# Graph attention, two layers: half of the prob transposes moved from TensorE to VectorE blocks and a bounce through DRAM, transpose and O two slots behind S and V

## The chip, the cores and the metric

The kernel runs on one core of one Trainium2 chip. The metric is the device time of one execution in microseconds (us).

## The reference

Two graph attention layers follow each other on 32 graphs of 256 nodes with 256 features, all in float32. For each graph and layer:

```python
Q, K, V = x @ Wq, x @ Wk, x @ Wv
sc = einsum('bld,bmd->blm', Q, K) / sqrt(256)
sc = where(adj == 0, -inf, sc); sc = where(all_inf, 0.0, sc)
w = softmax(sc, axis=-1)
y = x + einsum('blm,bmd->bld', w, V) @ Wo + bo
x = layer_norm(y, gamma, beta)
```

The output is x after the second layer; both layers use the same adj.

## The kernel before

The weights are multiplied together once: A = Wk Wq^T and C = Wv Wo. So a graph needs h = A x^T, then S = x h (scores) and V = x C (values already multiplied with Wo), then O = prob V. Every float32 operand of such a product is cut into a high part (written by ScalarE in the type fp32r) and a low part (what is left, one subtraction), and every product is three matmuls: low by high, high by low, high by high. Tiles named `_hi` and `_lo` are these parts.

One graph in one layer is an **item**; there are 64, in the order of `item_order`: from item 8 on two of one layer and two of the other alternate. Each engine has its own program, written out by hand, of 64 **slots**. In slot k of TensorE stand: `project_next` (h for a later item; `project_pair` makes half of h for two items at once, 6 matmuls of 512 columns), `transpose4` (four 128x128 transposes of `prob` of item k-1 into bank `ps_pt`), `scores_and_values` (12 matmuls of 512 columns into `ps_sv`, S and V side by side), and the product O of item k-1 (12 matmuls of 256 columns into `ps_o` or `ps_xt`).

The other engines in the same slot:

- ScalarE: high parts of h and of the transposed prob (`pt_hi`), squares of y of item k-2, high part of a later x (`xt_hi`), then for each of two halves the exponential (`prob`) and the high part of V (`v_hi`), then `normal` of item k-2.
- VectorE: `residual` (y from O of item k-2) with two small operations `neg_mean`, low parts of h (`hc_lo`) and of the transposed prob (`pt_lo`), a mask, and for each half a `RECIPROCAL` of one column and the masking with the row maximum; then `centred`, `v_lo`, and for the first layer `STREAM_TRANSPOSE` of `x_mid` (transpose inside 32x32 blocks) into `blocks`.
- GpSimd: adds beta (`x_mid` or `x_out`), `var_eps` and `rstd` (two tiny operations), `xt_lo`, `x_bias`.
- SyncE issues all DMAs from one queue, in program order.

The second layer needs x transposed. For 26 graphs (`TURNED`) VectorE's `blocks` are written to a DRAM tensor `bounce` and read back by four DMAs in block-transposed order into `xt_mid`; for 6 graphs (items in `UNTURNED`) TensorE transposes `x_mid` (`transpose_mid`, into `ps_xt`). The engines order their work by semaphores alone; each waits in program order, so a wait holds up all that is behind it on that engine.

Of the kernel before, what the change touches and what calls it, by code (L numbers as in the profile page):

```python
# [43 lines left out]
class Item:  # L44


    def __init__(self, layer, n, b, n2, n8, b4, round, mask, turned, b2, due, out_due):
        self.layer, self.n, self.b = layer, n, b
        self.turned, self.b2, self.due, self.out_due = turned, b2, due, out_due
        self.n2, self.n8, self.b4, self.round = n2, n8, b4, round  # L50
        self.mask = mask


def item_order(graphs):


    order = [(0, b) for b in range(6)] + [(1, 0), (1, 1)]
    for b in range(6, graphs, 2):
        order += [(0, b), (0, b + 1), (1, b - 4), (1, b - 3)]
    return order + [(1, b) for b in range(graphs - 4, graphs)]  # L60


def gnn_two_layers(nc, x, x_t, adj, weights, out):
# [7 lines left out]
    PAIRED = range(8, 60)  # L71
    BORROWED = range(60, 62)
    QUADS, QUAD = 4, 32
    TURNED = range(4, B - 2)
    IN_PLACE = range(6, 58)
    UNTURNED = [k for k, (layer, b) in enumerate(ORDER) if layer == 1 and b not in TURNED]
# [3 lines left out]
    def item(k):  # L80

        if not 0 <= k < ITEMS:
# [3 lines left out]
                    round=b // 4, mask=b % 8,  # L86
                    turned=b in TURNED, b2=(b - TURNED.start) % 2,
                    due=((b - TURNED.start) // 2 + 1) * DMA,
                    out_due=b // 2 * DMA)
# [37 lines left out]
    with ExitStack() as ctx:  # L127
# [13 lines left out]
        d_eps = sb("d_eps", [P, LC])  # L141
# [15 lines left out]
        x_mid = [sb(f"x_mid{i}", [P, LC, D]) for i in range(4)]  # L157
# [3 lines left out]
        bounce = [nc.dram_tensor(f"bounce{i}", [QUADS, QUAD, QUADS, P], F32, kind="Internal").ap() for i in range(2)]  # L161
# [828 lines left out]
```

## Time and profile before

| | |
|---|---|
| median of 3 runs | 414.23 us (414.2 to 414.76) |
| profiled execution, its own time | 412.87 us |
| its span | 410.8 us |
| TensorE busy | 401.0 us (98%) |
| VectorE, ScalarE, GpSimd busy | 344.7, 323.8, 295.5 us (84, 79, 72%) |
| data moved | 50.60 MB |

The span runs from the first to the last instruction in the profile; the execution's own time holds 2.07 us more around it. The median of the runs is 1.36 us above the profiled execution. A busy share is the time in which an engine has an instruction in work; on TensorE instructions overlap, so what one costs is the distance from its start to the start of the next.

### The profile page before, as it was taken

How to read it: one execution, taken by the hardware profiler on the slowest of the kernel's cores; microseconds unless marked ns; L12 is line 12 of the kernel's file. 1: busy time of each engine (PE TensorE's matmuls, PEld its weight loads, DVE VectorE, ACT ScalarE, POOL GpSimd, SP SyncE). 2: the span in 40 equal slices, each digit the busy share in tenths (PEclk: the TensorE clock that was granted, in tenths of full speed). 3: DMA queues.
4: the chain of work that ended last, by engine and by line, in shares of the span. 5: the costliest groups of instructions: out<-in, count | busy, mean ns of one | idle time of the engine just before them, and what ended most of it. 6: DMA issues, size and time to landing. Idle time of an engine off the chain costs nothing.

```text
span 410.8 us, 8250 instructions
## 1 busy us (share of the span) xinstructions
PE 401.0 (98%) x2330; PEld 350.6 (85%) x2330; DVE 344.7 (84%) x1166; ACT 323.8 (79%) x963; POOL 295.5 (72%) x319
## 2 busy tenths in 40 slices
PE   8999999999999999999999999999999999999992
PEld 7998988888888888888888888888888888889982
DVE  1478988988898898889889888888989888897987
ACT  3467878887897888888788888878888888787774
POOL 0636666687787868878786886878688687766654
PEclk9999999999999999999999999999999999999999
DMA  7974111623536053453615245261533612030012
GB/s 245 326 248 130 51 53 50 195 83 106 186 103 204 29 167 120 127 178 103 204 43 179 89 127 181 97 191 59 159 113 106 203 60 96 28 103 27 26 40 90
DMA packets 56652, 50.60 MB, mean 123 GB/s; under 512 B 4384, under 2 KB 53280, under 8 KB 56608
## 3 DMA queue, kind: packets, MB, share of 16 engines
q1 hardware_dynamic: 56608, 50.09, 38.8%
q8 instruction: 19, 0.31, 0.3%
q14 instruction: 25, 0.20, 0.2%
HBM read 34.87 MB, written 15.20 MB: 122 GB/s over the span
## 4 chain that ended last, share of the span: by engine, by line
PE 93%; DVE 3%; ACT 1%; issue 1%; POOL 0%; POOLq 0%; DVEq 0%
PE ps_sv L487 41%; PE ps_h L429 18%; PE ps_o L378 12%; PE ps_xt L378 9%; PE ps_pt L362 6%; PE ps_h L378 3%; DVE centred L724 1%; PE ps_xt L411 1%; PE ps_sv L460 1%; DVE y L761 1%; DVE v_lo L705 1%; ACT square L601 1%; PE ps_xt L362 1%; PE ps_sv L401 0%; PE ps_o L401 0%
## 5 line engine op out<-in xcount | busy, mean ns | idle before, releaser
L487 PE MATMUL ps_sv<-hc_hi,xt_lo 128*128 128x512 f32 x252 | 104.4, 414 | 0.0
L644 ACT ACTIVATE prob<-ps_sv,neg_max 128x256 f32<-128x256 f32 x128 | 60.8, 475 | 49.6 <-DVE neg_max L749 49.4
L487 PE MATMUL ps_sv<-hc_hi,xt_hi 128*128 128x512 f32 x252 | 98.8, 392 | 0.0
L487 PE MATMUL ps_sv<-hc_lo,xt_hi 128*128 128x512 f32 x252 | 98.2, 390 | 0.0
L909 POOL TENSOR_TENSOR x_out<-normal,beta 128x512 f32<-128x512 f32 x30 | 38.6, 1288 | 34.5 <-ACT normal L611 34.5
L611 ACT ACTIVATE normal<-centred,rstd 128x256 f32<-128x256 f32 x124 | 56.6, 507 | 3.7 <-issue 2.9
L487 PEld LDWEIGHTS ps_sv<-hc_hi,xt_hi 128*128 128x128 f32 x252 | 47.3, 188 | 10.9
L705 DVE TENSOR_TENSOR v_lo<-ps_sv,v_hi 128x512 fp32r<-128x512 f32 x64 | 44.2, 690 | 14.1 <-ACT v_hi L651 14.0
L487 PEld LDWEIGHTS ps_sv<-hc_lo,xt_hi 128*128 128x128 f32 x252 | 47.6, 189 | 8.1
L487 PEld LDWEIGHTS ps_sv<-hc_hi,xt_lo 128*128 128x128 f32 x252 | 47.4, 188 | 7.7
L749 DVE CUSTOM_DVE_ANT_0 ps_sv<-ps_sv,mask 128x256 f32<-128x256 f32 x128 | 53.1, 416 | 0.0
L883 POOL TENSOR_TENSOR xt_lo<-xt_in,xt_hi 128x512 fp32r<-128x512 f32 x31 | 40.7, 1313 | 16.5 <-ACT xt_hi L591 16.1
L904 POOL TENSOR_TENSOR x_mid<-normal,beta 128x512 f32<-128x512 f32 x32 | 41.1, 1286 | 15.5 <-ACT normal L611 11.3
L575 ACT ACTIVATE hc_hi<-ps_h 128x512 fp32r<-128x512 f32 x62 | 37.0, 596 | 15.2 <-PE ps_h L429 12.3
L928 POOL TENSOR_TENSOR rstd<-var_eps,minus_half 128x2 f32<-128x2 f32 x64 | 45.3, 708 | 5.0
L651 ACT ACTIVATE v_hi<-ps_sv 128x256 fp32r<-128x256 f32 x128 | 48.2, 376 | 0.0
L705 DVE TENSOR_TENSOR hc_lo<-ps_h,hc_hi 128x512 fp32r<-128x512 f32 x62 | 42.5, 686 | 4.8 <-ACT hc_hi L575 4.7
L745 DVE RECIPROCAL row_inv<-row_sum 128x1 f32<-128x1 f32 x126 | 20.3, 161 | 29.4 <-PE ps_sv L487 27.1
L926 POOL TENSOR_TENSOR var_eps<-square_sum,d_eps 128x2 f32<-128x2 f32 x64 | 16.6, 259 | 38.5 <-ACT square L601 37.4
L705 DVE TENSOR_TENSOR pt_lo<-ps_pt,pt_hi 128x512 fp32r<-128x512 f32 x63 | 42.9, 681 | 0.6 <-ACT pt_hi L575 0.6
L378 PE MATMUL ps_o<-v_lo,pt_hi 128*128 128x256 f32 x148 | 41.9, 283 | 0.0
L378 PE MATMUL ps_o<-v_hi,pt_hi 128*128 128x256 f32 x148 | 41.8, 283 | 0.0
(137 smaller groups left out, 1161.4 us busy)
## 6 DMA issues: line engine op xcount, KB each, us to landing
xt_in<-in_x_t_dram SPq DMA_DIRECT2D x32, 256.0 KB, 3.0
adj_in<-in_adj_dram SPq DMA_DIRECT2D x32, 256.0 KB, 5.3
x_in<-in_x_dram SPq DMA_DIRECT2D x32, 256.0 KB, 5.1
out_dram<-x_out SPq DMA_DIRECT2D x30, 256.0 KB, 3.3
bounce<-blocks SPq DMA_DIRECT2D x26, 256.0 KB, 2.1
xt_mid<-bounce SPq DMA_DIRECT2D x104, 64.0 KB, 2.0
w_WqT<-in_L_WqT_dram SPq DMA_DIRECT2D x2, 256.0 KB, 4.4
w_WkT<-in_L_WkT_dram SPq DMA_DIRECT2D x2, 256.0 KB, 4.9
```

The source lines that it names most:

```text
L378: last = nc.tensor.matmul(dst, h[:, f, rows], g[:, f, :], start=(i == 0), stop=(i == len(terms) - 1))
L429: last = nc.tensor.matmul(ps_h[:], a[it.layer][:, f, rows], xt[:, first:first + 2, f, :], start=(i == 0), stop=(i == len(terms) - 1))
L487: last = nc.tensor.matmul(ps_sv[it.n2][:, c, :, :], u[:, f, rows], h_and_c(w, k, f), start=(i == 0), stop=(i == len(terms) - 1))
L611: last = nc.scalar.activation(normal[it.n2][:, c, :], centred[it.n2][:, c, :], ACT.Identity, scale=rstd[it.n2][:, c:c + 1])
L644: last = nc.scalar.activation(prob[:, c, :], ps_sv[it.n2][:, c, 0, :], ACT.Exp, scale=-1.0, bias=neg_max[it.n2][:, c:c + 1], accum_out=row ...
L651: last = nc.scalar.activation(v_hi[it.n2][:, c, :], ps_sv[it.n2][:, c, 1, :], ACT.Copy)
L705: nc.vector.tensor_tensor(dst, src, hi.bitcast(F32), ALU.subtract).then_inc(done, 1)
L749: nc.vector.tensor_tensor_reduce(out=ps_sv[it.n2][:, c, 0, :], in0=ps_sv[it.n2][:, c, 0, :], in1=mask[it.mask][:, c, :], scale=1.0, scalar ...
L883: nc.gpsimd.tensor_tensor(xt_lo[it.n8][:], xt_in[it.b4][:], xt_hi[it.n8][:].bitcast(F32), ALU.subtract).then_inc(xt_lo_done, 1)
L904: nc.gpsimd.tensor_tensor(x_mid[it.b4][:], normal[it.n2][:], per_row(beta[0]), ALU.add).then_inc(mid_done, 1)
L909: nc.gpsimd.tensor_tensor(x_out[it.b4 % 2][:], normal[it.n2][:], per_row(beta[1]), ALU.add).then_inc(out_done, 1)
L928: nc.gpsimd.tensor_tensor(rstd[it.n2][:], var_eps[it.n2][:], minus_half[:], ALU.pow).then_inc(rstd_done, 1)
```

## The change

- `prob` has two buffers, `v_hi`, `v_lo` and `x_bias` have three. The transpose of prob and the product O of item j stand in slot j+2 (before: j+1), y in slot j+3, beta and the 32x32 blocks of `x_mid` one or two slots later. From item 59 on (`EXTRA`) the distance is one slot again, so slot 60 holds two transposes and two O products. `item_order` puts 8 graphs of the first layer ahead instead of 6.
- For the 25 items in `BY_BLOCKS` (8, 10, ... 56) TensorE doesn't transpose. In slot k VectorE turns the 32x32 blocks of prob (`p_blocks`), SyncE writes them to a DRAM tensor `p_bounce` and reads them back by four DMAs into `p_mid` (two former weight tiles); in slot k+2 ScalarE makes `pt_hi` from `p_mid` and GpSimd (before: VectorE) `pt_lo`.
- `x_mid` of all 32 graphs goes through `bounce`; `transpose_mid` is gone.
- `var_eps` moves from GpSimd to VectorE, as two operations of one column (`variance`). The two `RECIPROCAL`s of a slot become one (`invert`). y stays in PSUM for items 0 to 56 (before: 6 to 57).
- In ScalarE's slot `normal` stands near the start instead of at the end.

```diff
+    def turn_slot(j):
+        return j + 2 if j < EXTRA else j + 1
+    def y_slot(j):
+        return turn_slot(j) + 1
...
-    TURNED = range(4, B - 2)
-    IN_PLACE = range(6, 58)
+    IN_PLACE = range(0, 57)
+    EXTRA = 59
+    BY_BLOCKS = [k for k in range(8, 58) if k % 2 == 0]
...
# SyncE, slot k
+                for mid in mid_blocks(k):
+                    sp.wait_ge(blocks_done, mid.b + 1)
...
+                    sp.dma_start(bounce_in[mid.b4], blocks[mid.b2][:]).then_inc(bounced[mid.b4], DMA)
+                if by_blocks(it):
+                    r = rank(it)
+                    sp.wait_ge(p_blocks_done, r + 1)
+                    if r >= 2:
+                        sp.wait_ge(p_lo_done, r - 1)
+                    sp.dma_start(p_bounce_in[r % 2], p_blocks[:]).then_inc(p_bounced[r % 2], DMA)
...
+                if by_blocks(it):
+                    r = rank(it)
+                    sp.wait_ge(p_bounced[r % 2], (r // 2 + 1) * DMA)
+                    for b in range(QUADS):
+                        sp.dma_start(quads(p_mid[r % 2])[b * QUAD:(b + 1) * QUAD], p_bounce_out[r % 2][b]
+                                     ).then_inc(p_loaded[r % 2], DMA)
...
# TensorE
+            def average(it):
+                pt_ready(it)
+                wait_items(pe, v_lo_done, it)
+                o_bank_free(it)
+                product(o_bank(it.n), *pt_of(it), v_hi[it.n3], v_lo[it.n3]).then_inc(o_psum, 1)
...
# ScalarE
+            def high_half_of_pt(it):
+                if by_blocks(it):
+                    act.wait_ge(p_loaded[rank(it) % 2], (rank(it) // 2 + 1) * DMA * QUADS)
+                    wait_items(act, o_psum, it, lag=1)
+                    nc.scalar.activation(by_block(pt_hi), of_blocks_2(p_mid[rank(it) % 2]),
+                                         ACT.Copy).then_inc(pt_hi_done, 1)
+                    return
...
# VectorE
+            def blocks_of_prob(it):
+                wait_items(dve, prob_done, it)
+                if rank(it) > 0:
+                    dve.wait_ge(p_bounced[(rank(it) - 1) % 2], ((rank(it) - 1) // 2 + 1) * DMA)
+                turn_blocks(p_blocks, prob[it.n2]).then_inc(p_blocks_done, 1)
...
# GpSimd
+            def low_half_of_pt(it):
+                wait_items(pool, pt_hi_done, it)
+                nc.gpsimd.tensor_tensor(by_block(pt_lo), of_blocks_2(p_mid[rank(it) % 2]), by_block(pt_hi).bitcast(F32),
+                                        ALU.subtract).then_inc(p_lo_done, 1)
```

How this moves instructions is shown at three places. The first is TensorE where an O product ends and a slot of the middle of the program begins. Before, every slot has the transpose ahead of S and V:

```order
L429 MATMUL ps_h<-xt_lo,a_hi 128x512
L429 MATMUL ps_h<-xt_hi,a_hi 128x512
L362 MATMUL ps_pt<-ident,prob 128x128 x4
L487 MATMUL ps_sv<-hc_hi,xt_lo 128x512
L487 MATMUL ps_sv<-hc_lo,xt_hi 128x512
```

Of the changed kernel an even slot, from the end of O (into `ps_o` or `ps_xt`) to the first half of h; L475 is the product O, L527 is `project_pair`:

```order
L475 MATMUL ps_xt<-v_hi,pt_lo 128x256
L475 MATMUL ps_xt<-v_lo,pt_hi 128x256
L475 MATMUL ps_xt<-v_hi,pt_hi 128x256
L527 MATMUL ps_h<-xt_hi,a_lo 128x512
L527 MATMUL ps_h<-xt_lo,a_hi 128x512
```

and where an odd slot begins:

```order
L475 MATMUL ps_o<-v_hi,pt_hi 128x256
L459 MATMUL ps_pt<-ident,prob 128x128 x4
L527 MATMUL ps_h<-xt_hi,a_lo 128x512
L527 MATMUL ps_h<-xt_lo,a_hi 128x512
```

The transpose has left the even slots of the middle and stands at the head of the odd ones. The second place is VectorE, from the masking to the next slot. Before:

```order
L745 RECIPROCAL row_inv<-row_sum 128x1
L749 ISA ps_sv,neg_max<-ps_sv,mask 128x256
L749 ISA neg_max 128x1
L724 SCALAR_TENSOR_TENSOR centred<-ps_xt,neg_mean,gamma 128x256 x2
L705 TENSOR_TENSOR v_lo<-ps_sv,v_hi 128x512
L816 STREAM_TRANSPOSE blocks<-x_mid 128x4x4x32
L761 SCALAR_TENSOR_TENSOR ps_o,y_sum<-ps_o,row_inv,x_bias 128x256 x2
L771 TENSOR_SCALAR neg_mean<-y_sum 128x1 x2
L705 TENSOR_TENSOR hc_lo<-ps_h,hc_hi 128x512
L705 TENSOR_TENSOR pt_lo<-ps_pt,pt_hi 128x512
```

and now, the end of an even slot and the start of the odd one behind it:

```order
L852 TENSOR_SCALAR var_eps<-square_sum 128x1 x2
L886 ISA ps_sv,neg_max<-ps_sv,mask 128x256
L886 ISA neg_max 128x1
L863 SCALAR_TENSOR_TENSOR centred<-ps_xt,neg_mean,gamma 128x256 x2
L958 STREAM_TRANSPOSE p_blocks<-prob 128x4x4x32
L835 TENSOR_TENSOR v_lo<-ps_sv,v_hi 128x512
L900 SCALAR_TENSOR_TENSOR ps_o,y_sum<-ps_o,row_inv,x_bias 128x256 x2
L910 TENSOR_SCALAR neg_mean<-y_sum 128x1 x2
L880 RECIPROCAL row_inv<-row_sum 128x2
L835 TENSOR_TENSOR pt_lo<-ps_pt,pt_hi 128x512
L958 STREAM_TRANSPOSE blocks<-w_WvT 128x4x4x32
```

The blocks of prob stand ahead of `v_lo`, those of `x_mid` (now in a former weight tile, `w_WvT`) at the head of the slot. The third place is SyncE's queue over four slots of the middle. Before:

```order
L334 DMA bounce0<-blocks0 128x512
L341 DMA xt_mid0<-bounce0 32x4x128 x4
L279 DMA xt_in2<-in_x_t_dram 128x2x256
L334 DMA bounce1<-blocks1 128x512
L341 DMA xt_mid1<-bounce1 32x4x128 x4
L279 DMA xt_in3<-in_x_t_dram 128x2x256
L337 DMA out_dram<-x_out0 128x2x256
L279 DMA x_in2<-in_x_dram 128x2x256
L279 DMA adj_in2<-in_adj_dram 128x2x256
```

and now (L422 and L438 are the write and the reads of the bounce of prob; `w_Wo1` and `w_WvT1` are `p_mid`):

```order
L422 DMA p_bounce1<-p_blocks 128x512
L432 DMA xt_mid1<-bounce3 32x4x128 x4
L438 DMA w_Wo1<-p_bounce1 32x4x128 x4
L360 DMA xt_in3<-in_x_t_dram 128x2x256
L416 DMA bounce0<-blocks0 128x512
L360 DMA x_in2<-in_x_dram 128x2x256
L360 DMA adj_in2<-in_adj_dram 128x2x256
L416 DMA bounce1<-blocks1 128x512
L422 DMA p_bounce0<-p_blocks 128x512
L426 DMA out_dram<-x_out0 128x2x256
L438 DMA w_WvT1<-p_bounce0 32x4x128 x4
```

In every second p bounce the four reads of `xt_mid` stand between the write and the reads, in the other the store of an output.

## Rows read from the trace of the kernel before

**Rows 1.** The page: the span and the busy time of each engine.

```profile
span 410.8 us, 8250 instructions
PE 401.0 (98%) x2330; PEld 350.6 (85%) x2330; DVE 344.7 (84%) x1166; ACT 323.8 (79%) x963; POOL 295.5 (72%) x319
```

**Rows 2.** Windows, four slots: length, busy PE, PEld, DVE, ACT, POOL, clock, DMA share, GB/s.

```profile
169.70:193.77 24.07, 24.07 (x138) 20.83 (x138) 20.95 (x75) 20.09 (x61) 19.04 (x21) 1.00 0.44 132
```

**Rows 3.** Timeline of TensorE around a transpose: start us, us, line, operation.

```profile
181.00 0.39 PE L429 MATMUL ps_h<-xt_hi,a_hi 128*128 128x512 f32 x1
181.23 0.60 PE L362 MATMUL ps_pt<-ident,prob 128*128 128x128 f32 x4
...
181.90 0.40 PE L487 MATMUL ps_sv<-hc_lo,xt_hi 128*128 128x512 f32 x1
```

**Rows 4.** Timeline of TensorE in a slot with transpose_mid.

```profile
39.15 0.60 PE L362 MATMUL ps_pt<-ident,prob 128*128 128x128 f32 x4
...
40.26 0.39 PE L487 MATMUL ps_sv<-hc_lo,xt_hi 128*128 128x512 f32 x1
```

**Rows 5.** Groups by line on TensorE, VectorE, GpSimd: count, busy us, mean ns, idle.

```profile
L362 PE MATMUL ps_xt<-ident,x_mid 128*128 128x128 f32 x24 | 3.6, 273 | 0.0
...
L705 DVE TENSOR_TENSOR pt_lo<-ps_pt,pt_hi 128x512 fp32r<-128x512 f32 x63 | 42.9, 681 | 0.6 <-ACT pt_hi L575 0.6
L816 DVE STREAM_TRANSPOSE blocks<-x_mid 128x512 f32<-128x512 f32 x26 | 18.2, 701 | 0.0
...
L880 POOL TENSOR_TENSOR xt_lo<-xt_mid,xt_hi 128x512 fp32r<-128x512 f32 x26 | 33.6, 1293 | 0.0
L926 POOL TENSOR_TENSOR var_eps<-square_sum,d_eps 128x2 f32<-128x2 f32 x64 | 16.6, 259 | 38.5 <-ACT square L601 37.4
```

**Rows 6.** Timeline of all engines around a slot's end.

```profile
184.44 0.28 PE L378 MATMUL ps_o<-v_hi,pt_lo 128*128 128x256 f32 x1
184.72 0.41 DVE L749 CUSTOM_DVE_ANT_0 ps_sv<-ps_sv,mask 128x256 f32<-128x256 f32 x1
185.05 0.87 DVE L724 SCALAR_TENSOR_TENSOR centred<-ps_xt,neg_mean,gamma 128x256 f32<-128x256 f32 x2
...
185.69 0.37 ACT L651 ACTIVATE v_hi<-ps_sv 128x256 fp32r<-128x256 f32 x1
...
185.87 0.41 PE L429 MATMUL ps_h<-xt_hi,a_lo 128*128 128x512 f32 x1
...
186.70 0.70 DVE L816 STREAM_TRANSPOSE blocks<-x_mid 128x512 f32<-128x512 f32 x1
...
187.47 0.60 ACT L575 ACTIVATE hc_hi<-ps_h 128x512 fp32r<-128x512 f32 x1
...
188.28 0.21 DVE L771 TENSOR_SCALAR neg_mean<-y_sum 128x1 f32<-128x1 f32 x2
```

**Rows 7.** The DMA queue's timeline: one bounce.

```profile
187.43 0.34 SPq L334 DMA_DIRECT2D bounce<-blocks  x1
189.46 1.75 SPq L341 DMA_DIRECT2D xt_mid<-bounce  x4
```

**Rows 8.** Time to landing of the bounce's write (first row) and its reads (second).

```profile
DMA to landing us min/median/max: 2.0/2.1/3.6
...
DMA to landing us min/median/max: 1.8/2.0/2.9
```

**Rows 9.** Timeline of ScalarE near the start.

```profile
24.77 0.63 ACT L591 ACTIVATE xt_hi<-xt_in 128x512 fp32r<-128x512 f32 x1 [1.17 <-DMA xt_in<-in_x_t_dram]
```

**Rows 10.** Timeline of VectorE and GpSimd in the last 6 us.

```profile
405.03 1.67 DVE L724 SCALAR_TENSOR_TENSOR centred<-y,neg_mean,gamma 128x256 f32<-128x256 f32 x4
405.09 0.98 POOL L928 TENSOR_TENSOR rstd<-var_eps,minus_half 128x2 f32<-128x2 f32 x1
...
406.44 0.81 POOL L928 TENSOR_TENSOR rstd<-var_eps,minus_half 128x2 f32<-128x2 f32 x1
...
407.42 0.87 DVE L735 SCALAR_TENSOR_TENSOR normal<-centred,rstd,beta 128x256 f32<-128x256 f32 x2
```

More of the change, by code:

```diff
@@ L244, in of_blocks, with of_blocks_2, quads, pt_of @@
             return tile[:].rearrange("p a (c f j) -> p c f a j", c=LC, f=DC, j=QUAD)
+        def of_blocks_2(tile):
+            return quads(tile).rearrange("p a (c f j) -> p c f a j", c=LC, f=DC, j=QUAD)
+        def quads(tile):
+            return tile[:].rearrange("p c (h e) -> p (c h) e", e=P)
+        def pt_of(it):
+            return (extra_pt_hi, extra_pt_lo) if it.n == EXTRA else (pt_hi, pt_lo)
+        def pt_bank(it):
+            return ps_h if it.n == EXTRA else ps_pt
         def h_bank(k):
@@ L340, in slot @@
+                for done in at(beta_slot, k):
+                    if done.layer == 1:
+                        sp.wait_ge(out_done, done.b + 1)
+                        sp.dma_start(out_rows[done.b], x_out[done.b2][:]).then_inc(stored[done.b2], DMA)
+                for mid in mid_read(k):
+                    sp.wait_ge(bounced[mid.b4], mid.round * DMA + DMA)
+                    if mid.b >= 2:
+                        wait_items(sp, xt_lo_done, item(POS[1, mid.b - 2]))
                     for b in range(QUADS):
-                        sp.dma_start(xt_mid[mid.b2][b * QUAD:(b + 1) * QUAD], bounce_out[mid.b2][b]
+                        sp.dma_start(xt_mid[mid.b2][b * QUAD:(b + 1) * QUAD], bounce_out[mid.b4][b]
@@ L505, in slot @@
             def slot(k):
-                it, before = item(k), item(k - 1)
+                it = item(k)
+                for old in turned(k):
+                    if (k == old.n + 2 or old.n == EXTRA) and not by_blocks(old):
+                        turn(old)
                 project_next(k)
@@ L509, in slot @@
                     combine_weights(1, 0)
[L510 to L512 removed]
+                for old in turned(k):
+                    if k == old.n + 1 and old.n != EXTRA:
+                        turn(old)
                 if k == 3:
                     combine_weights(1, 1)
[L515 to L517 removed]
                 if k > 0:
@@ L621, in slot @@
             def slot(k):
-                it, before, old, added = (item(k + d) for d in (0, -1, -2, -4))
+                it = item(k)
                 for n in next_x(k):
@@ L714, in low_half_of_pt, with variance @@
             def low_half_of_pt(it):
-                low_half(it, pt_hi_done, pt_lo[:], ps_pt[:], pt_hi[:], pt_lo_done)
+                hi, lo = pt_of(it)
+                low_half(it, pt_hi_done, lo[:], pt_bank(it)[:], hi[:], pt_lo_done)
+            def variance(it):
+                wait_items(dve, square_done, it)
+                for c in range(LC):
+                    last = nc.vector.tensor_scalar(var_eps[it.n2][:, c:c + 1], square_sum[it.n2][:, c:c + 1], D * EPS,
+                                                   None, ALU.add)
+                last.then_inc(var_done, 1)
             def centre(it, k):
@@ L837, in _ @@
             residual(prior, LAST - 1)
-            for c in range(LC):
-                last = nc.vector.reciprocal(row_inv[end.n2][:, c:c + 1], row_sum[end.n2][:, c:c + 1])
-            last.then_inc(inv_done, 1)
+            invert(end)
             wait_items(dve, square_done, end, lag=2)
```

417 lines of the change are left out of this document (224 added, 193 removed).

## The prediction

> **What bounds the kernel now.** I read the page first. TensorE is busy for 401.0 of the 410.8 us of the span, VectorE for 344.7, ScalarE for 323.8, GpSimd for 295.5 [rows 1]. A share over the whole program can hide stages, so next comes a window of four slots in the middle, where the pattern of items repeats (two of the first layer, two of the second). It takes 24.07 us, and TensorE is in work for all 24.07 us of it, VectorE for 20.95, ScalarE for 20.09, GpSimd for 19.04; the granted clock is 1.00, so TensorE runs at 2.4 GHz throughout [rows 2]. Third, the timeline of TensorE: one matmul starts where the one before has left room, with no gap at the transposes or at the slot's ends [rows 3, 6]. So what leaves TensorE's program comes off the time, as long as the other engines bring their tiles in time.
>
> **What TensorE loses.** The matmul ahead of a transpose starts at 181.00 and the transpose at 181.23, so a step of these matmuls is 0.23 us. From the start of the four transposes (181.23) to the second matmul of S and V (181.90) are 0.67 us, in which one such step is held; the transposes cost 0.67 - 0.23 = 0.44 us [rows 3]. Their duration of 0.60 us is more than that, since they overlap with what follows. 25 items lose them: 25 x 0.44 = 11.0 us. The transposes of x_mid: where both kinds stand, the same stretch is 40.26 - 39.15 = 1.11 us instead of 0.67, so these cost 0.44 us too [rows 4]; there are 24 matmuls, that is 6 turns [rows 5], or 2.6 us. All other TensorE work stays: O moves one slot later in 59 items, and slot 60 makes up for it with two products. Together TensorE loses 13.6 us. Four middle slots become 24.07 - 2 x 0.44 = 23.19 us, an even slot about 5.58 and an odd one 6.02.
>
> **What the others get, per four slots.** VectorE: two `pt_lo` of 0.68 leave, two block transposes of 0.70 come [rows 5], and four times two small operations for `var_eps`, by the pair of equal form 0.21 us each [rows 6]: 20.95 - 1.36 + 1.40 + 0.84 = 21.83 us busy of 23.19. I give nothing for the dropped reciprocals. GpSimd: four `var_eps` of 0.26 leave, two low halves of the block form, 1.29 each, come [rows 5]: 19.04 - 1.04 + 2.58 = 20.6. ScalarE: the same number of instructions, about 20.1. All are below 23.19, VectorE by 1.36 us only. At least 3.12 us of VectorE's 24.07 are idle now, so more than half of its waits have to go. I think they do: the wait before masking stands where VectorE is early and TensorE late, and it shrinks by what VectorE has more to do; and `centred` plus the blocks of prob (0.87 and 0.70) now lie over the time in which ScalarE makes prob and `v_hi`, 185.05 to 186.06 [rows 6].
>
> **The new chain, prob to O.** Let O of slot k start at 184.44, as in the trace. Masking of the second half starts at 184.72, `v_hi` behind the exponential at 185.69, `centred` ends at 185.92 [rows 6]. The blocks of prob then take 0.70 and end at 186.62. SyncE writes; the reads of a bounce are issued 189.46 - 187.43 = 2.03 us behind its write, four of them in 1.75 us, so the last at 1.3 us [rows 7], and it lands 2.0 us later [rows 8]: 186.65 + 2.03 + 1.3 + 2.0 = 192.0, or 7.55 us after O began. Slot k+2 begins 1.43 us (185.87 - 184.44) and one odd slot, 6.02, after that point: 7.45. There ScalarE first has xt_hi and `normal`. Now it has the same two between `v_hi` and `hc_hi`, which starts 187.47 - 185.87 = 1.60 us into the slot [rows 6]. So the data is there 1.5 us before ScalarE asks. The high half (about 0.6, as hc_hi) and GpSimd's low half (1.29) with 0.1 of signals end 3.6 us into the slot. O begins at 5.58 - 1.43 = 4.15. Another 0.5 us are spare, 2.0 in all. The four reads of xt_mid that SyncE has between write and reads in every second bounce take 1.75 us of the 2.03 it would wait anyway, and are free; the store of an output in the others needs `add_beta` of GpSimd, which by the sum of its work is done before 5.9 us into the slot, when the write is issued. The three other DMAs behind the reads come late by up to 4 us, but are needed four slots on. GpSimd's low half stands behind xt_lo, which can start when ScalarE's first instruction is done and ends about 2 us into the slot, before `pt_hi` is there.
>
> **Start and end.** Near the start ScalarE waits until 24.77 for a load of xt_in [rows 9]. The first transpose and O now stand one slot later, so TensorE comes to slot 2 some 1.9 us (0.44 + 1.43) earlier and could wait for that load instead, at most these 1.9 us. The low half of that tile is needed for h in slot 3, some 4 us after the load; I take 0. At the end `var_eps` of item 62 now stands on VectorE behind `centred`. Now `rstd` of item 62 starts at 405.09, beside `centred`, and `rstd` of item 63 at 406.44 [rows 10]. In the new order `centred` of item 62 is done at 405.03 + 0.84, its `var_eps` at 406.1, that of item 63, behind the second `centred`, at 407.1; `rstd` of item 63 runs to 407.9 instead of 407.25. The last output comes 0.7 us later.
>
> **The sum.** 11.0 + 2.6 - 0.7 - 0 = 12.9 us. Against the profiled execution, 412.87, that gives 400.0, with a span near 397.9. The median of the runs is 1.36 us above that execution, so for the median I forecast 414.23 - 12.9 = 401.3 us.
>
> **Rivals.**
>
> 1. *The bounce of prob is late.* For it speaks that the two legs landed in up to 3.6 and 2.9 us, 1.5 and 0.9 above their medians [rows 8], and that 31 more bounces of 0.5 MB load the queue; against it, that the queue's share was 0.44 only [rows 2]. With both legs at their longest each time the data comes 2.4 us later, 0.4 more than is spare: 25 x 0.4 = 10 us back, 411.3 us. From 2.5 us later on (12.9 / 25 = 0.52 above the spare) the kernel would be slower. The Trainium skill (DMA: Bandwidth & Descriptors, Latency and other measured facts) has HBM access at 0.2 us on average and 2 us at high load; by an estimate from that page both legs could be 1.8 us longer, which would be 1.6 us per item beyond the spare and 441 us. The landing rows of this trace stay below that.
> 2. *VectorE becomes the bound, the case on the other side.* Its waits stay as they are: 21.83 + 3.12 = 24.95 us for four slots, 0.88 more than before, in 12 such stretches 10.6 us; less 2.6, plus 0.7: 422.9 us. For it speaks that in-order waits on ScalarE can't all be filled, and that VectorE has the least room. Against it, that most of the waits are for TensorE's scores. It decides on VectorE's idle time per four slots: up to 1.36 us costs nothing, from 2.40 us the kernel is slower than before.
> 3. *TensorE isn't the bound that it seems.* Its weight loads are in work for 85% only [rows 1]. If that 15% were room that the removed transposes merely widen, the gain would be nothing and the end's 0.7 us would remain: 414.9 us. The distances between starts in [rows 3] speak against it, as there is no gap. The Trainium skill (Perfetto Trace Analysis, Identifying the Most-Contended Engine) says that matmul busy time is a bad measure of how near TensorE is to its limit, and to take the weight loads' share; that would point to this rival.
>
> **Chances and range.** The forecast has 0.76, with its own range 399.3 to 404.5 (0 to 1.9 us at the start, some tenths per four slots for late tiles, or nothing lost at the end). Rival 1 in part or in full has 0.11, of it 0.03 beyond the point of no gain; rival 2 has 0.10, half of it between the two limits of idle time, half slower; rival 3 has 0.03. The range of 8 in 10 reaches toward rival 1: 399 to 409. A measurement of this kernel can tell about 0.2% (0.8 us) from no change. Faster 0.89, same 0.03, slower 0.08.
>
> **What would show it.** Right: TensorE in work for all of a four-slot window of 23.2 us; the first matmul of h straight behind O in even slots; no row in which O or ScalarE's high half waits for the bounce; VectorE idle for under 1.4 us in that window; 2.6 us won where the transposes of x_mid stood; the `rstd` of the last two items 0.7 us or so later, counted from the last O, than before. Wrong: waits of `ps_o` or `ps_xt` on GpSimd's `pt_lo` (rival 1 if ScalarE waits for a DMA ahead of it, else GpSimd's own order); S and V waiting for `hc_lo` or `v_lo` (rival 2); a window of 23.2 us in the middle but more than 2 us lost before slot 10 or after slot 57. The weakest steps are the idle time of VectorE, for which there is no row of the new order, and the landing times under more traffic.

## The result

The changed kernel takes 408.99 us in the median of four runs (408.34 to 409.64), against 414.22 us before (413.14 to 414.76): the ratio is 0.9877, interval 0.9849 to 0.9906. The gain is 5.2 us, and 12.9 were forecast. The time is just inside the range of 399 to 409, whose upper end had been put there for rival 1; most of what filled it was something else, so that is luck. The size of the gain is not what the steps gave. The profiled execution took 409.53 us with a span of 407.7, so the span fell by 3.1 us where the forecast had 12.9: 9.8 us have to be found.

### What came as forecast

The page of the kernel after, span and busy times [rows 1]:

```profile
span 407.7 us, 8347 instructions
PE 389.1 (95%) x2206; PEld 339.8 (83%) x2206; DVE 343.9 (84%) x1229; ACT 318.2 (78%) x963; POOL 321.3 (79%) x286
```

TensorE has 11.9 us less work, but its share fell from 98 to 95%: it now waits. A window like that of [rows 2], four slots of the middle (it begins in the O of slot 27 and is as long as from S and V of slot 28, at 185.62, to that of slot 32, at 208.66):

```profile
183.73:206.77 23.04, 23.04 (x130) 20.14 (x129) 20.61 (x77) 19.79 (x62) 20.76 (x19) 1.00 0.59 183
```

The steady state is as forecast and a little better: 23.04 us instead of 24.07, where 23.19 was forecast, TensorE in work for all of it. VectorE has 20.61, not 21.83, and idles for 2.43 us without holding anybody up, so its idle time did not have to fall to 1.36. More than half of that difference is the term for the dropped reciprocals, which I had put at nothing: eight took 1.3 us in the window before, four take 0.6 now. TensorE around the start of a slot whose item needs no turn, and of the next, which has one [rows 3]:

```profile
195.63 0.28 PE L475 MATMUL ps_xt<-v_hi,pt_hi 128*128 128x256 f32 x1
195.75 0.40 PE L527 MATMUL ps_h<-xt_hi,a_lo 128*128 128x512 f32 x1
...
197.14 0.39 PE L585 MATMUL ps_sv<-hc_hi,xt_lo 128*128 128x512 f32 x1
...
201.29 0.60 PE L459 MATMUL ps_pt<-ident,prob 128*128 128x128 f32 x4
201.65 0.48 PE L527 MATMUL ps_h<-xt_hi,a_lo 128*128 128x512 f32 x1
```

h starts straight behind O at 195.75. S and V follow at 197.14 and, a turn later, at 203.12 behind 201.29: slots are 5.54 us without a turn and 5.98 with one. The difference is the 0.44 us of the forecast; both are 0.04 shorter than I put them. In this window nothing waits for the bounce of prob.

### Where the 9.8 us are

From the starts of S and V, slot by slot, I take what each stretch has above the pattern of 5.54 and 5.98 us (in the first slots: above the same stretch in a kernel without the stall, below):

| stretch | us | above its pattern | TensorE waits for |
|---|---|---|---|
| slot 2 to 3 | 9.54 | 1.95 | pt_lo and hc_hi, behind a late xt_in |
| slot 7 to 8 | 7.36 | 1.30 | xt_lo of a turned x |
| inside slot 9 | 4.62 | 0.70 | hc_lo |
| slots 11 to 13 | 13.33 | 1.81 | pt_lo by GpSimd, hc_lo, the end of S and V |
| slots 22, 24, 52, 54 | 25.19 | 1.27 | pt_lo by GpSimd in three of them, below |
| slot 57 to 58 | 9.51 | 3.97 | xt_lo of graph 29, then the clock |
| slot 58 to 59 | 6.35 | 0.37 | clock, S and V |

They sum to 11.4 us. Steps that came out better than forecast give 2.4 of it back: 0.15 us in each of twelve four-slot stretches (23.04 instead of 23.19) and 0.6 at the end. That leaves 9.0 of the 9.8 us.

The waits of TensorE, longest first in total (engine, tile, releaser, us, times, longest):

```profile
PE ps_h L527 <- POOL xt_lo L1036: 2.4, 1, 2.4
PE ps_h L527 <- DVE hc_lo L835: 2.2, 2, 1.6
PE ps_h L475 <- POOL xt_lo L1036: 1.7, 2, 1.1
PE ps_o L475 <- DVE pt_lo L835: 1.2, 1, 1.2
...
PE ps_o L475 <- POOL pt_lo L1045: 0.9, 2, 0.7
```

The first three are h waiting for x or its own low half, the fourth is O in slot 2; they are traced below.

The last 0.8 us hide in what I compared with, because all versions below have the same two waits:

```profile
73.83 0.47 PE L527 MATMUL ps_h<-xt_hi,a_lo 128*128 128x512 f32 x1 [1.63 <-DVE hc_lo L835]
386.88 0.39 PE L475 MATMUL ps_h<-xt_hi,a_lo 128*128 128x256 f32 x1 [0.64 <-POOL xt_lo L1036]
```

The first is in slot 9. The table counts 0.70 of it, since even the fastest version measured below waits 0.95 us there. At the like place before, in slot 7, the wait was 0.25 us, and from S and V to that h it was 1.87 us against 2.47 in the fastest version. The second is in slot 61, where O and the wait take 2.23 us instead of 1.43. There the reads of x were issued at 373.47, but ScalarE makes `xt_hi` only at 384.60, behind its squares. Together these are 0.6 + 0.8 = 1.4 us. Against them, the stretch from slot 2 to 3 takes 7.59 us without its stall and took 8.11 before, 0.5 better. The difference of 0.9 us is the missing 0.8, as far as these roundings go.

**The bounce of prob.** In the table's slots 22, 52 and 54 ScalarE's high half waits for the reads (0.91, 0.51 and 0.73 us), for example in slot 22:

```profile
151.39 0.63 ACT L713 ACTIVATE pt_hi<-w_WvT 128x512 fp32r<-128x512 f32 x1 [0.91 <-DMA w_WvT<-p_bounce]
```

There the reads were issued 4.31 us behind their write (148.00 and 143.69), and O starts at 153.44, right behind GpSimd's low half, which ends at 153.39. These three slots are 0.41, 0.41 and 0.22 us too long. The last row of the waits, `pt_lo` by GpSimd, is mostly not this: 0.73 of its 0.9 us stand in slot 12, where the high half waited for no DMA; ScalarE was late there, after 2.70 us of waiting for the masking.

**The start.** ScalarE ahead of O in slot 2 [rows 9]:

```profile
25.55 0.63 ACT L700 ACTIVATE xt_hi<-xt_in 128x512 fp32r<-128x512 f32 x1 [2.50 <-DMA xt_in<-in_x_t_dram]
26.09 0.58 ACT L717 ACTIVATE pt_hi<-ps_pt 128x512 fp32r<-128x512 f32 x1
```

The load lands no earlier than before, TensorE comes earlier, and `pt_hi` stands behind `xt_hi` on ScalarE: O starts at 27.45 after 1.19 us of waiting. How long this stretch is differs between executions: in the six other versions without an early load of this tile it was 8.60 to 10.48 us. I had looked at what needs that tile (h in slot 3), and not at what is queued behind the instruction that waits for it.

**Slots 7 to 13.** SyncE's queue around slots 5 to 7 [rows 7]:

```profile
46.79 0.34 SPq L416 DMA_DIRECT2D bounce<-blocks  x1
48.82 1.76 SPq L432 DMA_DIRECT2D xt_mid<-bounce  x4
50.62 0.43 SPq L360 DMA_DIRECT2D xt_in<-in_x_t_dram  x1
...
51.61 0.47 SPq L360 DMA_DIRECT2D adj_in<-in_adj_dram  x1
52.82 0.34 SPq L416 DMA_DIRECT2D bounce<-blocks  x1
56.38 3.10 SPq L432 DMA_DIRECT2D xt_mid<-bounce  x4
```

The reads, which wait for the write to land, come 2.03 us behind it for graph 0 and 3.56 us for graph 1. In between SyncE has issued 768 KB of loads that it had held back: from 34 to 47 us it stood in its wait for the first blocks. Over the whole kernel the write's time to landing went from a median of 2.1 [rows 8] to 3.1:

```profile
DMA to landing us min/median/max: 2.0/3.1/4.5
```

In the same slots the mask became long. First the groups of that instruction before and after (min/median/max ns), then VectorE and GpSimd in slot 12 of the kernel after:

```profile
L823 DVE TENSOR_SCALAR mask<-adj_in x32: 415/417/533, 12.8 to 364.1; 128x512 bf16<-128x512 int32 x32
```

```profile
L979 DVE TENSOR_SCALAR mask<-adj_in x32: 398/437/1529, 12.5 to 343.8; 128x512 bf16<-128x512 int32 x32
```

```profile
88.09 1.52 DVE L979 TENSOR_SCALAR mask<-adj_in 128x512 bf16<-128x512 int32 x1
89.53 0.68 DVE L835 TENSOR_TENSOR hc_lo<-ps_h,hc_hi 128x512 fp32r<-128x512 f32 x1
```

```profile
88.03 1.30 POOL L1061 TENSOR_TENSOR w_WkT<-normal,beta 128x512 f32<-128x512 f32 x1
```

A mask that starts 0.06 us behind a GpSimd TENSOR_TENSOR ends at 89.61, 0.28 us behind that one's end at 89.33; the masks at 52.71 and 59.88 do the same (1.53 and 1.52 us). Where the mask starts first, it takes 0.41 and the GpSimd instruction takes 1.48 instead of 1.30. So one of the two waits for the other. Before, three masks in the timeline touched a GpSimd TENSOR_TENSOR and none took over 0.53. The Trainium skill (SBUF — State Buffer, Who interferes with whom) says that VectorE in a two-port mode, which `tensor_scalar` can enter, and GpSimd hold one shared port pair exclusively, and that whoever is first keeps it for the whole instruction. The trace agrees, with 1.52 us against 0.42.

**Slot 58.** SyncE, then TensorE, then windows (columns as in [rows 2]):

```profile
349.70 0.34 SPq L416 DMA_DIRECT2D bounce<-blocks  x1
353.80 0.34 SPq L422 DMA_DIRECT2D p_bounce<-p_blocks  x1
...
354.71 1.93 SPq L432 DMA_DIRECT2D xt_mid<-bounce  x4
356.69 1.86 SPq L438 DMA_DIRECT2D w_WvT<-p_bounce  x4
```

```profile
357.59 0.28 PE L475 MATMUL ps_xt<-v_hi,pt_hi 128*128 128x256 f32 x1
360.31 0.80 PE L527 MATMUL ps_h<-xt_hi,a_lo 128*128 128x512 f32 x1 [2.44 <-POOL xt_lo L1036]
360.90 0.63 PE L527 MATMUL ps_h<-xt_lo,a_hi 128*128 128x512 f32 x1
```

```profile
356.00:358.00 2.00, 1.87 (x14) 1.49 (x12) 2.00 (x10) 0.57 (x4) 1.91 (x2) 1.00 0.59 168
358.00:360.00 2.00, 0.00 (x0) 0.00 (x0) 0.33 (x1) 1.71 (x7) 1.00 (x1) 1.00 0.66 198
360.00:362.00 2.00, 1.69 (x4) 1.42 (x5) 1.56 (x6) 1.43 (x6) 0.91 (x2) 0.57 0.17 58
```

The bounce of x of graph 29 was written at 349.70, but its reads come at 354.71: SyncE waits until 353.80 for the blocks of prob of item 56, whose write is ahead in its program. In the middle that x is needed six slots later; at the end of the order, in two. TensorE stands for 2.44 us, and after that wait the granted clock is 0.57 in the next window: the matmuls of h start every 0.43 us, at 1.2 GHz, not every 0.23, and h takes 2.72 us instead of 1.39.

**The end.** VectorE and GpSimd in the last stretch [rows 10]:

```profile
402.40 0.21 DVE L852 TENSOR_SCALAR var_eps<-square_sum 128x1 f32<-128x1 f32 x2
402.52 0.87 DVE L863 SCALAR_TENSOR_TENSOR centred<-y,neg_mean,gamma 128x256 f32<-128x256 f32 x2
...
404.39 0.88 DVE L874 SCALAR_TENSOR_TENSOR normal<-centred,rstd,beta 128x256 f32<-128x256 f32 x2
```

```profile
402.69 1.60 POOL L1083 TENSOR_TENSOR rstd<-var_eps,minus_half 128x2 f32<-128x2 f32 x2 [1.84 <-DVE var_eps L852]
```

From S and V of slot 63 to the end of the span it is 14.31 us, before 14.17: 0.14 later and not 0.7. The two `rstd` now stand one behind the other.

### The profile page after: what moved, and what is told of

Same layout as the page of the kernel before. It is cut to its first block and busy times, and to the rows that moved or that the text cites. A ratio compares the mean times of both kernels' runs of the same rounds, so it can differ in the third digit from the quotient of the medians.

```text
span 407.7 us, 8347 instructions
## 1 busy us (share of the span) xinstructions
PE 389.1 (95%) x2206; PEld 339.8 (83%) x2206; DVE 343.9 (84%) x1229; ACT 318.2 (78%) x963; POOL 321.3 (79%) x286
## 5 line engine op out<-in xcount | busy, mean ns | idle before, releaser
L585 PE MATMUL ps_sv<-hc_hi,xt_lo 128*128 128x512 f32 x252 | 99.2, 394 | 0.0
L886 DVE CUSTOM_DVE_ANT_0 ps_sv<-ps_sv,mask 128x256 f32<-128x256 f32 x128 | 54.4, 426 | 17.2 <-PE ps_sv L585 17.0
L1036 POOL TENSOR_TENSOR xt_lo<-xt_mid,xt_hi 128x512 fp32r<-128x512 f32 x32 | 41.9, 1310 | 20.8 <-ACT xt_hi L696 20.8
L835 DVE TENSOR_TENSOR v_lo<-ps_sv,v_hi 128x512 fp32r<-128x512 f32 x64 | 43.2, 675 | 14.7 <-ACT v_hi L784 14.7
L527 PE MATMUL ps_h<-xt_hi,a_lo 128*128 128x512 f32 x104 | 43.9, 422 | 4.6 <-POOL xt_lo L1036 2.4
L1077 POOL TENSOR_TENSOR x_bias<-x_in,bo 128x512 f32<-128x512 f32 x32 | 42.0, 1314 | 5.4 <-DVE ps_xt L900 2.7
L527 PE MATMUL ps_h<-xt_lo,a_hi 128*128 128x512 f32 x104 | 41.5, 399 | 0.0
L527 PE MATMUL ps_h<-xt_hi,a_hi 128*128 128x512 f32 x104 | 41.3, 397 | 0.0
L475 PE MATMUL ps_o<-v_hi,pt_lo 128*128 128x256 f32 x128 | 36.8, 287 | 2.2 <-DVE pt_lo L835 1.2
```

The costliest lines, as they stand in the source:

```text
L527: last = nc.tensor.matmul(ps_h[:], a[it.layer][:, f, rows], xt[:, first:first + 2, f, :], start=(i == 0), stop=(i == len(terms) - 1))
L585: last = nc.tensor.matmul(ps_sv[it.n2][:, c, :, :], u[:, f, rows], h_and_c(w, k, f), start=(i == 0), stop=(i == len(terms) - 1))
L835: nc.vector.tensor_tensor(dst, src, hi.bitcast(F32), ALU.subtract).then_inc(done, 1)
L886: nc.vector.tensor_tensor_reduce(out=ps_sv[it.n2][:, c, 0, :], in0=ps_sv[it.n2][:, c, 0, :], in1=mask[it.mask][:, c, :], scale=1.0, scalar ...
L1036: nc.gpsimd.tensor_tensor(by_block(xt_lo[it.n8]), of_blocks(xt_mid[it.b2]), by_block(xt_hi[it.n8]).bitcast(F32), ALU.subtract).then_inc(xt ...
L1077: nc.gpsimd.tensor_tensor(x_bias[it.n3][:], src[:], per_row(bo[it.layer]), ALU.add).then_inc(x_bias_done, 1)
```

## The experiments

Each time has the ratio to the kernel before, measured beside it (its median 413.1 to 414.2); "after" is 0.9877.

**The reads of x ahead of the write of prob in slot 56.**

```diff
 def slot(k):                 # shortened
+    if k == 56:
+        read_mid(k)          # the four reads of xt_mid, moved from below
     if by_blocks(it): ... p_bounce write ...
```

> The changed kernel, with one difference: in slot 56 of SyncE's queue the four reads of xt_mid (graph 29) stand ahead of the write of the last p bounce instead of behind it. Theory A (queue order): the reads were landed late only because the write ahead of them waited until 353.80 for the blocks of prob; TensorE's wait of 2.4 us for xt_lo in slot 58 goes, and with it the 3 us or so at the lower clock (0.57 of full) that followed it, about 1.6 us: 4.0 us less than the changed kernel's 409.0, 405.0 us. Rival B (the bounce itself is too long for its one slot, blocks in slot 56 and use in slot 57): the reads land at most 1 us earlier, 408 us or more, and the wait in slot 58 stays over 1.5 us.

408.00 us, 0.9857 (0.9826 to 0.9888). The reads are now issued 2.1 us behind their write, at 352.81, the wait of slot 58 falls to 1.3 us and the clock does not fall. But the write of prob waits in turn and comes at 354.82. So the high and low halves of item 56 are late two slots on, and through GpSimd and VectorE the prob that TensorE turns in slot 60 (second row):

```profile
PE ps_h L534 <- POOL xt_lo L1043: 1.3, 1, 1.3
...
PE ps_h L466 <- ACT prob L784: 0.8, 1, 0.8
```

Both bounces do not fit. From slot 57 to slot 60 it is 19.59 us instead of 20.80, so 1.2 us are won and not 4. (The medians differ by 1 us, with overlapping intervals. This profiled execution, the slowest of its four, also lost time in slots 9 and 10: after a wait of 1.94 us for `hc_lo` the granted clock was 0.50 from 74 to 76 us.)

**xt_in(4) is loaded ahead of the second layer's WvT.**

```diff
 load_adj(2)
+wait_items(sp, xt_lo_done, item(0))
+load(xt_in[0], xt_rows[4], xt_loaded[0])
 load_weight(1, "WvT", vo_loaded)
```

> The changed kernel, with one difference: the load of x transposed for graph 4 is issued in the opening list of loads, ahead of the last two weights, and not behind the whole list. Theory A (the deferred transpose and O no longer cover this load): ScalarE's wait of 2.5 us for it and the two stalls of TensorE behind it (1.3 us at the first O, 0.5 us at the next h) go, 1.8 us less, 407.2 us. Rival B (the loads that are now later, weights of the second layer, take its place): no change or a new wait of TensorE for ps_sv's weights in slot 3, 408.5 to 410 us.

406.96 us, 0.9838 (0.9806 to 0.9869): 2.0 us, as theory A had it. Slot 2 to 3 takes 7.59 us instead of 9.54, and 7.58 or 7.59 in each of the eight later versions with this load.

**The mask behind the low halves of h and prob.**

```diff
-                if it.layer == 0 and k > 0:
-                    make_mask(it)
                 if next_h(k) is not None:
                     low_half_of_h(item(next_h(k)), next_h(k))
...
+                if it.layer == 0 and k > 0:
+                    make_mask(it)
                 mask_scores(it, 0)
```

> The changed kernel, with one difference: VectorE makes the mask behind the low half of h instead of ahead of it, as in the kernel before. In the changed kernel six masks of the first 14 slots took 0.97 to 1.53 us instead of 0.42, each beside an instruction of GpSimd that had started just before. Theory A (the long masks delay hc_lo): TensorE's waits for hc_lo in slot 12 (0.7 us) and for pt_lo of GpSimd behind it (0.9) go, 1 to 2 us less, 407.0 to 408.0. Rival B (the masks are long wherever they stand and something else orders these slots): within 0.5 us of 409.0.

417.78 us, 1.0092 (1.0071 to 1.0114): the nearer of the two theories missed by over 8 us. The masks are no shorter, and every fourth slot takes 6.7 us instead of 5.98:

```profile
L979 DVE TENSOR_SCALAR mask<-adj_in x32: 417/737/1162, 12.8 to 352.3; 128x512 bf16<-128x512 int32 x32
```

```profile
PE ps_o L475 <- POOL pt_lo L1045: 5.8, 12, 0.8
```

Directly ahead of the masking a mask's time is on the path scores, prob, `v_hi`, and it still waits for GpSimd (median 0.74). Where it was, VectorE had waited for `hc_hi` anyway. That the mask shares something with GpSimd is not refuted by this, only the place was worse.

**All of prob turned by TensorE.** `BY_BLOCKS = []`.

> The changed kernel without its p bounce: all items' prob is turned by TensorE, with the distance of two slots, the x bounce for all graphs and all else as in the changed kernel. Theory A (TensorE is the bound in the middle and 25 turns are worth 0.52 us each, as the slots' starts in the trace show: 23.04 us for four slots against 24.07): 13.0 us more, less what the p bounce cost elsewhere (0.9 in slot 13, about 1 in four slots of the middle, and 4.0 at slot 56 to 58, where the reads of xt_mid no longer stand behind a waiting write): 409.0 + 13.0 - 5.9 = 416 us, 1.9 above the kernel before. Rival B (the p bounce gives little and the losses are all of the later O and the later start): 411 us or less.

412.29 us, 0.9966 (0.9948 to 0.9985), between the two. All middle slots take 5.98. So turning 25 items by blocks is worth 0.89% or 3.7 us net. By the table it is 25 x 0.44 = 11.0 less what stands in slots 11 to 13, 22, 24, 52, 54 and 57 to 59, which are all gone here (7.4): 3.6. The stalls of slots 2, 7 and 9 stay, they belong to the other half of the change. Masks are long here too (median 0.76), even in the middle (1.01 us in every fourth slot), and nobody waits for them there: a long mask costs only where what stands behind it is needed at once.

**The loads behind both bounces in slots 5 to 13** (the block of xt_in, x_in and adj_in goes to the end of SyncE's slot).

> The changed kernel, but in slots 5 to 13 SyncE issues the loads of later graphs (xt_in, x_in, adj_in) behind the writes and reads of both bounces instead of ahead of them. Theory A: of the early stalls, the one ahead of slot 8 (T 61.49 + 1.65, 1.3 us too long) and the ones in slots 9 and 10 (ps_h waits 1.6 us for hc_lo, behind an xt_hi that waits 1.28 us for the reads) come from bounces that stand behind loads in SyncE's queue; moved ahead they go, about 2.5 us: 406.5 us against 409.0. Theory B: the bounces share the DMA engines with those loads whichever comes first, or the round trip by itself is longer than the slots leave: at most 0.5 us is won, 408.5 us or more.

409.39 us, 0.9921 (0.9893 to 0.9949): theory B. Nothing was won, and the write for graph 1 is still right behind loads, for a reason that the queue's rows show: SyncE was held ahead of them, so "last in slot 5" is just ahead of slot 6.

**Item 56 turned by TensorE.** `BY_BLOCKS` ends at 54.

> The changed kernel, but prob of item 56 is turned by TensorE (24 items by blocks instead of 25). Theory A: the stall of slots 57 and 58 (O 4.07 instead of 1.43, h 2.72 instead of 1.39 at a clock of 0.57, S and V 3.08 instead of 2.72: 4.3 us) comes from the blocks of item 56, whose write and reads stand in SyncE's queue around the last reads of a turned x; one turn more costs 0.44: 409.0 - 4.3 + 0.44 = 405.1 us. Theory B: the x bounce of graph 29 is too late by itself at the end, where slots without a first-layer item follow one another: less than 1 us is won, 408.0 us or more.

406.57 us, 0.9836 (0.9807 to 0.9865). That is 0.41% or 1.7 us better than after, where A said 3.9; the profile has more. Slots 57 to 59 take 12.89 us instead of 15.86, the clock around slot 58 stays at 1.00, and h of slot 58 still waits 0.7 us for xt_lo (the stretch is 0.9 too long). In that execution the start alone lost 0.55 us more (10.09 in slot 2). So A holds for place and cause, and about a quarter of the stall is x's own chain.

**Three edits together** (early xt_in, loads last, item 56), and **item 54 as well**.

> Three edits at once on the changed kernel: xt_in(4) is loaded ahead of the second layer's WvT (2.0 us by itself), loads behind the bounces in slots 5 to 13, and item 56 turned by TensorE. Theory A, the losses are separate places of one queue and add: 409.0 - 2.0 - 2.5 - 3.9 = 400.6 us. Theory B, each stall removed uncovers another one behind it, so that half of the sum comes: 404.5 us or more.

> As the kernel with three edits, but item 54 is turned by TensorE too (23 items by blocks). Theory A: item 54's bounce is free by then and its turn costs 0.44 us: 0.4 us slower than with 24. Theory B: it still holds back the x bounces of graphs 28 and 29, which slots 56 to 58 need: 0.5 to 1.5 us faster than with 24.

404.82 us, 0.9805 (0.977 to 0.984), and 404.95 us, 0.9807 (0.9789 to 0.9826). The expected 400.6 did not come. But the loads alone had won nothing, and what the other two had won alone, 0.39 and 0.41%, gives 0.9797, inside the interval: here nothing shows that one stall uncovers another. With 54 on TensorE too, the slots from 55 to 59 are 5.98 each and no wait is left there. It is no faster: the turn takes 0.44 us back of the 0.73 by which slot 57 to 58 had been too long.

**A mask with a stride.**

```diff
-nc.vector.tensor_scalar(mask[it.mask][:], adj_in[it.b4][:], 0.0, MASKED, ...
+nc.vector.tensor_scalar(odd_even(mask[it.mask]), odd_even(adj_in[it.b4]), 0.0, MASKED, ...
+# odd_even: "p c (e two) -> p c two e"
```

> The changed kernel with the mask's TENSOR_SCALAR (adj_in to mask) run over even elements and then odd ones, the same 512 elements a partition at a stride of two. Theory A: the mask takes up to 1.53 us instead of 0.42 because in its fast form it cannot run beside a TENSOR_TENSOR of GpSimd (1.3 us) and waits for it; at a stride it has no fast form, takes 0.55 to 0.6 us everywhere, none is over 0.7, and the S and V of slot 12 that took 3.62 (hc_lo late behind the mask of 88.09 + 1.52) takes about 2.8: 1 to 2 us won, 407.5 us. Theory B: the long masks have another cause (their input's transfer, or a place in the order), stay long, and the time stays at 409.0 us or rises by up to 0.5.

409.44 us, 0.9914 (0.9892 to 0.9936). The remedy failed, and A was wrong that a stride would end the wait; but the rows speak for the wait itself:

```profile
53.76 1.57 DVE L983 TENSOR_SCALAR mask<-adj_in 128x512 bf16<-128x512 int32 x1
```

```profile
53.71 1.30 POOL L1065 TENSOR_TENSOR w_WvT<-normal,beta 128x512 f32<-128x512 f32 x1
```

The mask again ends 0.32 us behind GpSimd's end at 55.01, and where it hardly waits it takes 0.44 to 0.49 us, against 0.41 to 0.45 at the same places without a stride. So a stride costs 0.04 us and does not keep it from waiting for GpSimd. The Trainium skill (VectorE: DVE Perf Modes, What auto-detection actually checks) says that an instruction with one source takes the two-port mode if source and destination are in SBUF with outermost dimensions both even or equal. That holds for this mask with and without the stride, and the trace agrees: 0.44 and 0.41 us where it hardly waits, 1.57 and 1.53 us where it does.

**The loads of slots 6 and 7 deferred by two slots**, and **with the strided mask**.

> The kernel with three edits (404.8 us), but the loads that SyncE issued in slots 6 and 7 are issued in slots 8 and 9, and the ones of 8 and 9 in 10 and 11, so that no load is in flight beside the x bounces of graphs 1 and 2. Theory A: the stall ahead of slot 8 (h waits 0.9 us for xt_lo) is a bounce write that lands after 3.7 us instead of 2.0 to 2.1 behind 786 KB of loads: it lands after about 2.1 us, the stall goes, and slot 9's after it: 1.5 to 2.5 us won, 402.8 us. Theory B: what is late there is the engines' own chain (the mask of 1.53 us ahead of hc_lo, the low half on GpSimd behind x_bias and beta), and less than 0.5 us is won: 404.3 us or more.

> The kernel with three edits (404.8 us) with the deferred loads and the strided mask. Theory A, both causes hold and add: 401.5 us. Theory B, one of them alone is real: 403 to 404 us.

406.78 us, 0.9828 (0.9805 to 0.9851), and 406.11 us, 0.9833 (0.9814 to 0.9852): no better than the three edits. The wait of slot 8 stayed, since the loads of slot 5 still stood ahead of graph 1's write. But the next one had none ahead, and shows the effect:

```profile
51.04 0.34 SPq L427 DMA_DIRECT2D bounce<-blocks  x1
54.85 2.69 SPq L443 DMA_DIRECT2D xt_mid<-bounce  x4
58.19 0.34 SPq L427 DMA_DIRECT2D bounce<-blocks  x1
60.24 1.73 SPq L443 DMA_DIRECT2D xt_mid<-bounce  x4
```

3.81 us behind loads, 2.05 without. In slots 12 and 14 it became worse, and this is rival 1: with the moved loads in the queue, ScalarE waits 0.51 and 2.40 us there for the reads of prob's bounce, and S and V with the wait behind them take 4.25 and 4.49 us instead of 2.72.

**The loads of slot 6 ahead of the wait for the first blocks; the masks up to slot 13 ahead of v_lo of the slot before; both.**

```diff
 # SyncE, on the kernel with three edits
-                if not (5 <= k < 14):
+                if not (6 <= k < 14):
                     next_loads(k)
+                if k == 5:
+                    next_loads(6)
 # VectorE
-                if it.layer == 0 and k > 0:
+                if it.layer == 0 and k > 13:
                     make_mask(it)
...
+                if k < 13 and ORDER[k + 1][0] == 0:
+                    make_mask(item(k + 1))
                 if by_blocks(it):
                     blocks_of_prob(it)
                 low_half(it, v_hi_done, v_lo[it.n3][:], ps_sv[it.n2][:, :, 1, :], v_hi[it.n3][:], v_lo_done)
```

> The kernel with three edits (404.8 us), but the loads of slot 6 are issued ahead of SyncE's wait for the first blocks in slot 5, when the DMA engines are idle, instead of just ahead of the write of graph 1's bounce. Theory A (queue): that write lands after 2.1 us instead of 3.7, the four reads are issued in 1.8 us, the wait of h in slot 7 for xt_lo (0.9 to 1.2 us) goes: about 1.2 us won, 403.6 us. Theory B (GpSimd lock): the chain of slots 7 to 9 is set by masks of 1.5 us; 404.5 us or more.

> The kernel with three edits (404.8 us), but up to slot 13 each mask is made at the end of the slot before, ahead of v_lo, where VectorE waits for v_hi (0.4 us) and GpSimd mostly waits too. Theory A (lock): those masks take 0.4 to 0.55 us, the S and V of slots 8 and 12 that took 3.0 to 3.6 take 2.7 to 2.8, and O of slot 11 (2.4) becomes shorter: 1.5 to 2 us won, 403.1 us. Theory B (queue): the masks are short but the stalls stay where the transfers are late: 404.5 us or more. Theory C: as with the mask behind hc_lo, the new place is itself on a chain (mask to v_lo to O) and it is slower, 405.5 us.

> Both of these edits on the kernel with three. If both causes are real and stand in different slots they add: 401.9 us. If one hides the other: 403 to 404 us.

> As the kernel with both, but the mask is made ahead of v_lo in every slot. Theory A (lock): also the masks of 0.75 us in slots 24 and 54 and the wait of S and V there go (0.2 to 0.4 us each, 0.8 in all): 401.1 us. Theory C (a chain through v_lo or, where blocks of prob follow, through the bounce's write): slower by 0.5 us per slot of the first layer or less, up to 410 us.

404.50 us, 0.9772 (0.9745 to 0.98); 404.49 us, 0.9771 (0.9726 to 0.9816); both 401.48 us, 0.9696 (0.9663 to 0.973); in all slots 401.91 us, 0.9715 (0.9671 to 0.9759). Against the three edits (0.9805) each alone gives 0.3%, with overlapping intervals, and both 1.1%, with separate ones. Measured side by side, the version with both takes 3.0 us less than either alone, and its slowest execution (402.20 us) is below the fastest of theirs (402.41). The queue of the version with both, and TensorE's waits in it:

```profile
51.02 0.34 SPq L425 DMA_DIRECT2D bounce<-blocks  x1
53.12 1.73 SPq L441 DMA_DIRECT2D xt_mid<-bounce  x4
```

```profile
PE ps_h L539 <- DVE hc_lo L847: 0.9, 1, 0.9
PE ps_h L539 <- POOL xt_lo L1050: 0.7, 1, 0.7
...
PE ps_h L487 <- POOL xt_lo L1050: 0.6, 1, 0.6
PE ps_o L487 <- POOL pt_lo L1059: 0.4, 1, 0.4
```

The reads are 2.10 us behind their write, not 3.56 to 3.81. From S and V of slot 7 to those of slot 13 it is 38.31 us with both, 42.43 with the queue's edit alone and 41.20 with the masks' alone; the changed kernel has 41.49. So each cause is real, as taking it away wins 3.0 us once the other is gone. What each wins by itself is not shown. The version with three edits has 43.54 us in this stretch, but its profiled execution was the slowest of its four (406.84 us, median 404.82). In that of the queue's edit TensorE waited 2.20 us for `hc_lo` in slot 9, and the granted clock was 0.50 from 73 to 76 us. And the same program took 41.49, 42.73, 41.52 and 41.66 us here in four executions (the changed kernel, and the versions with the reads moved in slot 56, with the early xt_in and with item 56 on TensorE). Whether each hides the other is therefore not shown. In all slots the mask's new place is neither better nor worse: slots 24 and 48 now have 0.4 and 0.5 us too much. The 0.8 us expected did not come. The version with both edits beats the kernel before by 12.8 us and the changed one by 1.8%.

## Why the prediction was wrong, step by step

- **The steady state: right.** 0.44 us per turn held exactly (5.98 against 5.54), four slots took 23.04 us, nothing waited for prob's bounce there, VectorE was not the bound. Rival 3 fell too: in the middle the removed work came off the time one for one. Of the working of the chain, one reading is off: by its own numbers the write is issued 6.36 us into the slot (186.65 - 180.29) and not 5.9, which only adds room.
- **"I take 0" at the start: wrong, 1.95 us.** The bound of 1.9 held here only just, and the value was chosen from its wrong end. `xt_hi` waits on ScalarE, and `pt_hi` of the moved turn is queued behind it. The early load gave the 2.0 us back.
- **"Needed four slots on" and "free": wrong where the order of items ends, 4.3 us.** SyncE's wait for the blocks of prob stands ahead of the reads of x. It is harmless while x is needed six slots later and not in slot 58, with the clock's fall on top (1.33 of h and 0.36 of S and V). With item 56 on TensorE 0.9 us and the turn are left.
- **The bounces of x in slots 5 to 9 were not costed at all, part of 3.8 us in slots 7 to 13.** The change turns six more x by blocks, the first of them where the order has the fewest slots between write and use, and SyncE's wait for the first one holds the loads back until they stand ahead of the next one's write. I had worked out prob's chain, and took the old x bounce for known.
- **The mask beside GpSimd was not seen, the rest of these 3.8 us.** I moved VectorE's and GpSimd's instructions as sums of their durations of before. In the new order a mask of 0.42 starts 0.06 behind an instruction that it can't run beside. That both causes are real is shown by taking each away with the other gone, 3.0 us each; together they give 3.2 of the 3.8 us back (38.31 against 41.49). How the 3.8 us split between them is open.
- **The waits in slots 9 and 61 were not costed, 1.4 us.** h waits for its own low half where the pairs begin, and for the low half of the last x, which ScalarE makes late in its own order. Every version has both waits, so their cause is not shown beyond these rows.
- **The end: right in sign, 0.14 instead of 0.7.**
- **Rival 1** came true in three of the 25 items, for 1.0 us in all; the bounce of prob cost its most by making x's bounce late. The sign that did show was the last one named: 23 us in the middle, and more than 2 us lost before slot 10 and after slot 57.

Open is what stands behind the 0.2 us of slot 24, and the remaining 0.9 us of slot 58, where x's chain seems too long by itself; also which part of the early 3.8 us is which.

## What to carry to other kernels

A window of the middle prices a change per item, and it was right to 0.15 us in 23 here; what it leaves out is the first and last items, where the distance between making a tile and using it is shortest, so walk through these slots one by one, queue by queue. For each wait that is added or moved, on SyncE above all, list what stands behind it and how many slots it has *there*, not in the middle; a queue held by a wait issues its loads late and in front of something urgent. And check which instructions of VectorE and GpSimd come to lie side by side: their durations don't simply carry over.

## What the hardware showed that I had not expected

- A TENSOR_SCALAR from int32 to bf16 in SBUF, 0.42 us alone, takes up to 1.53 us beside a GpSimd TENSOR_TENSOR and ends 0.28 to 0.32 us after it; started first, it makes that one 1.48 instead of 1.30 us.
- The reads that wait for a write of 256 KB to DRAM were issued 2.0 to 2.1 us behind it with no loads just ahead, and 3.6 to 3.8 us behind it with 768 KB of loads issued 1 to 2 us ahead on the same queue.
- After a wait of 2.44 us TensorE was granted 1.2 GHz for some 3 us; after waits of 1.3 and 0.7 us at the same place it was not slowed. In other versions the clock fell after waits of 1.94, 2.20 and 2.28 us, and did not after one of 2.01.
